# Softmax denominators of two attentions inverted as 128x8 by way of a DRAM scratch

**Profiler page.** The page is one execution under the profiler, slowest core; times in us unless marked ns, Lnnn a source line. Parts: engine busy times, 40 slices in busy tenths (PEclk is TensorE's granted clock), DMA queues, the critical chain, the costliest instruction groups (busy, mean ns, idle before and its releaser), DMA issues.

```text
span 2337.5 us, 42084 instructions; the slowest of 8 cores (2317.9 to 2337.5 us)
## 1 busy us (share of the span) xinstructions
PE 2116.1 (91%) x13605; PEld 833.1 (36%) x13605; DVE 1212.1 (52%) x2054; ACT 1350.6 (58%) x1401; POOL 524.2 (22%) x953
## 2 busy tenths in 40 slices
PE   3779999997899999999899999999987889999996
PEld 1323332223344444444422222222223334444442
DVE  3367777757674355114444555554536677435213
ACT  2258888873584334203388999998993466017402
POOL 2114445445431120003100000000005562121002
PEclk9899999989999999999999999999998899999998
DMA  8131111141467641220223333233221356732236
GB/s 196 32 68 42 47 44 43 50 166 41 135 223 255 203 112 65 68 77 19 28 68 87 88 90 94 84 92 88 73 47 40 113 175 212 244 123 75 80 99 216
DMA packets 161067, 239.70 MB, mean 103 GB/s; under 512 B 40436, under 2 KB 86292, under 8 KB 160856
## 3 DMA queue, kind: packets, MB, share of 16 engines
q1 hardware_dynamic: 115992, 180.87, 25.4%
q0 software_dynamic: 44864, 56.13, 9.8%
HBM read 184.76 MB, written 41.94 MB: 97 GB/s over the span
## 4 chain that ended last, share of the span: by engine, by line
PE 66%; DVE 9%; ACT 9%; issue 8%; POOL 4%; DMA 2%; DVEq 0%; ACTq 0%; SPq 0%; POOLq 0%
PE psA L1225 11%; PE psA L1267 8%; PE psB L1267 8%; PE psB L1834 5%; PE psB L1225 5%; ACT pbuf L2113 5%; PE psA L777 4%; PE psA L1883 4%; PE psB L1895 3%; PE psB L1907 3%; PE psB L815 2%; ACT pbuf L1018 2%; PE psA L336 2%; PE psA L730 2%; PE psB L829 1%
## 5 line engine op out<-in xcount | busy, mean ns | idle before, releaser
L2113 ACT ACTIVATE pbuf<-psA,negb 128x1024 bf16<-128x1024 f32 x512 | 537.7, 1129 | 38.3 <-PE psA L1883 32.1
L1018 ACT ACTIVATE pbuf<-psA,nb 128x1024 bf16<-128x1024 f32 (+1 forms) x320 | 296.4, 989 | 68.2 <-PE psA L777 67.1
L1225 PE MATMUL psA<-xT,wb 128*128 128x512 bf16 x1408 | 316.4, 382 | 12.2 <-ACT hbuf L1523 6.3
L1267 PE MATMUL psA<-wb,hbuf 128*128 128x512 bf16 x896 | 232.4, 379 | 0.5 <-DVE s_ss L1479 0.5
L1267 PE MATMUL psB<-wb,hbuf 128*128 128x512 bf16 x896 | 231.9, 379 | 0.0
L1883 PE MATMUL psA<-qpair,kpair 64*128 64x512 bf16 x1024 | 200.8, 387 | 14.2 <-ACT pbuf L2113 12.5
L1225 PEld LDWEIGHTS psA<-xT,wb 128*128 128x128 bf16 x1408 | 137.4, 98 | 178.5 <-issue 20.2
L1895 PE MATMUL psB<-pbuf,v_km 128*64 128x512 bf16 x1024 | 194.6, 387 | 0.6 <-ACT pbuf L2113 0.6
L702 POOL DMA_DIRECT2D rB<-rdn x256 | 133.1, 527 | 179.1 <-DVE rdn L962 176.4
L940 DVE TENSOR_SCALAR pbuf<-pbuf 128x1024 bf16<-128x1024 bf16 (+1 forms) x320 | 128.7, 406 | 83.8 <-ACT pbuf L1018 83.1
L1225 PE MATMUL psB<-xT,wb 128*128 128x512 bf16 x640 | 146.3, 382 | 3.8 <-ACT hbuf L1523 3.8
(11 more groups left out here) (248 smaller groups left out, 3016.8 us busy)
## 6 DMA issues: line engine op xcount, KB each, us to landing
wb<-wq_scr SPq DMA_DIRECT2D x144, 256.0 KB, 2.6
wq_scr<-wb POOLq DMA_DIRECT2D x128, 256.0 KB, 4.6
wraw<-w1t SPq DMA_DIRECT2D x32, 512.0 KB, 5.0
wraw<-w2t SPq DMA_DIRECT2D x32, 512.0 KB, 5.2
al_wf<-wupt SPq DMA_DIRECT2D x64, 256.0 KB, 3.0
al_wf<-wdnt SPq DMA_DIRECT2D x64, 256.0 KB, 2.9
wraw<-wupt SPq DMA_DIRECT2D x32, 512.0 KB, 5.2
wraw<-wdnt SPq DMA_DIRECT2D x32, 512.0 KB, 4.8
```

The source lines that it names most:

```text
L1018: e.activation(k.pbuf[it.e % NP0][:].rearrange("p (h c) -> p h c", c=512)[:, :, it.off:512], slot.rearrange("p (h c) -> p h c", c=512)[:, ...
L1225: mm = e.matmul(ff_pair(k, hc)[:, th * 512:(th + 1) * 512], f.wb[(p * 64 + 2 * hg + c // 4) % NW][:, (c % 4) * 256 + hx * 128:(c % 4) * 25 ...
L1267: return e.matmul(ff_bank(k, tt), f.hbuf[:, hc * 1024 + tt * 128:hc * 1024 + (tt + 1) * 128], w[:, (hc % 2) * 512:(hc % 2 + 1) * 512], sta ...
L2113: e.activation(k.pbuf1[n % NP1][:], k.psA[:, (n % 2) * 1024:(n % 2 + 1) * 1024], AF.Exp, scale=1.0, bias=k.negb[j % 2][:]).then_inc(k.s["a ...
```

**Timings so far.**

- time, median of 2 runs (us): 2339.32 (2337.52 to 2341.11)
- profiled execution: time, span of its slowest core (us): 2339.2, 2337.5
- share of the span busy: PE, ACT, DVE, POOL: 91%, 58%, 52%, 22%
- first attention, reciprocals start (us): 159.4 to 527.5, 64 of them, 946 ns each
- second attention, reciprocals start (us): 1192.8 to 1749.7, 64 of them, 945 ns each
- window 159 to 529: PE, ACT, DVE, POOL busy (us of 370): 344.0, 298.4, 271.7, 170.5
- window 1193 to 1750: PE, ACT, DVE, POOL busy (us of 557): 524.0, 517.4, 285.6, 23.2
- granted TensorE clock in these windows: 0.97, 0.99

**Reference program.**

```python
# x: (8, 2048, 1024), float32
x = x + layernorm(L0_attn(layernorm(x)))   # causal, 16 heads, latent q/kv, rope, scores clipped at +-80
x = x + layernorm(L0_ffn(layernorm(x)))    # 8-bit fixed point, 1024 -> 4096 -> 1024
x = x + layernorm(L1_attn(layernorm(x)))   # full attention, 16 heads of 64
x = x + layernorm(L1_ffn(layernorm(x)))    # ternary, rms-normalised, 1024 -> 4096 -> 1024

# L0_attn, after the projections
scores = jnp.clip(jnp.einsum('bhqd,bhkd->bhqk', Q, K), -80.0, 80.0)
scores = jnp.where(causal, scores, -jnp.inf)
weights = jax.nn.softmax(scores / jnp.sqrt(jnp.float32(d_qk)), axis=-1)
attn = jnp.einsum('bhqk,bhkd->bhqd', weights, V)
# L1_attn
attn = jax.nn.softmax(scores.astype(jnp.float32), axis=-1)
ctx = jnp.einsum('bhqk,bhkd->bhqd', attn, v)
```

**Modification.** The strip is copied out of PSUM in one 128x256 copy. Then one row of each of its 4 groups goes to DRAM (`draw`, 1024 numbers), is read back as 128x8 (`dsum`), inverted there (`dinv`: GpSimd by a power of -1 in the first attention, VectorE by a reciprocal in the second), stored to DRAM (`dscr`), and read back by two DMAs, each of which repeats 512 numbers over 64 partitions of `rB`. So a block has 5 DMAs in place of 8, and 4 of the landings come one after the other. In the first attention GpSimd waits for each landing itself; the multiply of block g-1 stands behind the first DMA of block g, and the strip is copied ahead of the block's values. In the second the four steps are spread over the block's step slots. The waits elsewhere are renumbered to match.

```diff
@@ -617,6 +619,27 @@
     if kc % 2 == 0 or kc == 1:
         return []
     return [it.e - x for x in range(3 if kc == 3 else 1, -1, -1)]
+
+
+def den_rows(k, g, den):
+
+    return dict(out=k.draw[g % 2].rearrange("(q c) -> q c", c=256), in_=den[0:128:32, :])
+
+
+def den_gather(k, g, dst):
+
+    return dict(out=dst[:], in_=k.draw[g % 2].rearrange("(p c) -> p c", c=8))
+
+
+def den_store(k, g, src):
+
+    return dict(out=k.dscr[g % 2].rearrange("(p c) -> p c", c=8), in_=src[:])
+
+
+def den_spread(k, g, dst, h):
+
+    return dict(out=dst[h * 64:(h + 1) * 64, :],
+                in_=k.dscr[g % 2][h * 512:(h + 1) * 512].partition_broadcast(64))
 
 
 def l0_sync(e, k):
...
@@ -692,19 +715,37 @@
                 in_=k.h["w_o"].rearrange("(k p) m -> p k m", p=128)).then_inc(k.s["w_o"], 16)
 
 
-    for g in range(32):
-        e.wait_ge(k.s["v_r0"], 2 * g + 2)
-        if g >= 2:
-            e.wait_ge(k.s["g_nm"], g - 1)
-        for q in range(4):
-            for half in range(2):
-                row = 64 * (q // 2) + 32 * half
-                e.dma_start(out=k.rB0[g % 2][row:row + 32, (q % 2) * 256:(q % 2 + 1) * 256],
-                            in_=k.rdn0[g % 2][32 * q:32 * q + 32, :]).then_inc(k.s["d_rb0"], 16)
-        e.wait_ge(k.s["d_rb0"], 128 * (g + 1))
+    def scale(g):
+        e.wait_ge(k.s["d_rb0"], 32 * (g + 1))
         e.wait_ge(k.s["v_c0"], g + 1)
         e.tensor_tensor(k.attn[:, g * 512:(g + 1) * 512], k.acc0[g % 2][:], k.rB0[g % 2][:], ALU.mult
                         ).then_inc(k.s["g_nm"], 1)
+
+    for g in range(32):
+        e.wait_ge(k.s["v_r0"], g + 1)
+        if g >= 2:
+            e.wait_ge(k.s["d_den"], 16 * (g - 1))
+        e.dma_start(**den_rows(k, g, k.rdn0[g % 2])).then_inc(k.s["d_row"], 16)
+        if g:
+            scale(g - 1)
+        e.wait_ge(k.s["d_row"], 16 * (g + 1))
+        if g >= 2:
+            e.wait_ge(k.s["g_inv"], g - 1)
+        e.dma_start(**den_gather(k, g, k.dsum[g % 2])).then_inc(k.s["d_den"], 16)
+        e.wait_ge(k.s["d_den"], 16 * (g + 1))
+        if g >= 2:
+            e.wait_ge(k.s["d_inv"], 16 * (g - 1))
+        e.tensor_tensor(k.dinv[g % 2][:], k.dsum[g % 2][:], k.mone[:, 0:8], ALU.pow).then_inc(k.s["g_inv"], 1)
+        e.wait_ge(k.s["g_inv"], g + 1)
+        if g >= 2:
+            e.wait_ge(k.s["d_rb0"], 32 * (g - 1))
+        e.dma_start(**den_store(k, g, k.dinv[g % 2])).then_inc(k.s["d_inv"], 16)
+        e.wait_ge(k.s["d_inv"], 16 * (g + 1))
+        if g >= 2:
+            e.wait_ge(k.s["g_nm"], g - 1)
+        for h in range(2):
+            e.dma_start(**den_spread(k, g, k.rB0[g % 2], h)).then_inc(k.s["d_rb0"], 16)
+    scale(31)
 
 
 def l0_pre_bank(k, x):
...
@@ -957,9 +996,8 @@
             return
         e.wait_ge(k.s["t_on0"], it.e + 1)
         if g >= 2:
-            e.wait_ge(k.s["d_rb0"], 128 * (g - 1))
-        c = (part - 1) * 128
-        e.reciprocal(k.rdn0[g % 2][:, c:c + 128], k.psB[:, 1024 + c:1152 + c]).then_inc(k.s["v_r0"], 1)
+            e.wait_ge(k.s["d_row"], 16 * (g - 1))
+        e.tensor_copy(k.rdn0[g % 2][:], k.psB[:, 1024:1280]).then_inc(k.s["v_r0"], 1)
 
     units = {u.at: u for u in k.l0u}
     for it in items:
...
@@ -967,18 +1005,14 @@
             fill(it)
             continue
         clamp(it)
-        for x in todo:
-            norm(*x)
-        todo = []
         if it.e >= LAG0 and steps[it.e - LAG0].last:
             done = steps[it.e - LAG0]
+            norm(done, 1)
             norm(done, 0)
-            norm(done, 1)
-            todo = [(done, 2)]
         if it.e + 1 in units:
             unit(units[it.e + 1])
-    for part in range(3):
-        norm(steps[-1], part)
+    norm(steps[-1], 1)
+    norm(steps[-1], 0)
 
 def l0_scalar(e, k):
     rstd, nmr = k.small["ln0_rstd"], k.small["ln0_nmr"]
...
@@ -1624,7 +1658,8 @@
         parts = []
         for g in ended:
             parts.append((g, 0))
-            todo += [(g, 1), (g, 2)] + [None] * 8 + [(g, 3), (g, 4)]
+            todo += [(g, 1), None, None, (g, "gather"), None, None, (g, 2), None, None, (g, "spread"), None, None,
+                     (g, 3), (g, 4)]
         if todo and not ended:
             x = todo.pop(0)
             parts += [x] if x else []
...
@@ -1734,23 +1769,35 @@
             src = k.h["wdnt"][c * 128:(c + 1) * 128, q * 512:(q + 1) * 512]
         e.dma_start(out=k.alw[i % 2][:], in_=src).then_inc(k.s[f"al{i % 2}"], 16)
 
-    def spread(g):
-
-        e.wait_ge(k.s["v_rc"], 2 * g + 2)
-        if g:
-            e.wait_ge(k.s["v_nr"], g)
-        for q in range(4):
-            for half in range(2):
-                row = 64 * (q // 2) + 32 * half
-                e.dma_start(out=k.rB[row:row + 32, (q % 2) * 256:(q % 2 + 1) * 256],
-                            in_=k.rden[32 * q:32 * q + 32, :]).then_inc(k.s["d_rb"], 16)
+    def spread(g, part):
+
+        if part == 1:
+            e.wait_ge(k.s["v_rc"], g + 1)
+            if g >= 2:
+                e.wait_ge(k.s["d_den1"], 16 * (g - 1))
+            e.dma_start(**den_rows(k, g, k.rden)).then_inc(k.s["d_row1"], 16)
+        elif part == "gather":
+            e.wait_ge(k.s["d_row1"], 16 * (g + 1))
+            if g >= 2:
+                e.wait_ge(k.s["v_inv"], g - 1)
+            e.dma_start(**den_gather(k, g, k.dsum[g % 2])).then_inc(k.s["d_den1"], 16)
+        elif part == 2:
+            e.wait_ge(k.s["v_inv"], g + 1)
+            if g >= 2:
+                e.wait_ge(k.s["d_rb"], 32 * (g - 1))
+            e.dma_start(**den_store(k, g, k.dinv[g % 2])).then_inc(k.s["d_inv1"], 16)
+        elif part == "spread":
+            e.wait_ge(k.s["d_inv1"], 16 * (g + 1))
+            if g:
+                e.wait_ge(k.s["v_nr"], g)
+            for h in range(2):
+                e.dma_start(**den_spread(k, g, k.rB, h)).then_inc(k.s["d_rb"], 16)
 
     piece(0)
     piece(1)
     for n, parts in enumerate(l1_norms_at()):
         for g, part in parts:
-            if part == 2:
-                spread(g)
+            spread(g, part)
         i = l1_piece_at(n)
         if i is not None and i + 2 < 128:
             piece(i + 2)
...
@@ -2003,17 +2050,21 @@
             if g:
                 e.wait_ge(k.s["v_at"], g)
             e.tensor_copy(k.acc1[:], k.psB[:, 0:512]).then_inc(k.s["v_cp"], 1)
-        elif part <= 2:
+        elif part == 1:
             e.wait_ge(k.s["t_on"], 16 * (g + 1))
             if g:
-                e.wait_ge(k.s["d_rb"], 128 * g)
-            c = (part - 1) * 128
-            e.reciprocal(k.rden[:, c:c + 128], k.psB[:, 512 + c:640 + c]).then_inc(k.s["v_rc"], 1)
+                e.wait_ge(k.s["d_row1"], 16 * g)
+            e.tensor_copy(k.rden[:], k.psB[:, 512:768]).then_inc(k.s["v_rc"], 1)
+        elif part == 2:
+            e.wait_ge(k.s["d_den1"], 16 * (g + 1))
+            if g >= 2:
+                e.wait_ge(k.s["d_inv1"], 16 * (g - 1))
+            e.reciprocal(k.dinv[g % 2][:], k.dsum[g % 2][:]).then_inc(k.s["v_inv"], 1)
         elif part == 3:
-            e.wait_ge(k.s["d_rb"], 128 * (g + 1))
+            e.wait_ge(k.s["d_rb"], 32 * (g + 1))
             e.wait_ge(k.s["v_cp"], g + 1)
             e.tensor_tensor(k.acc1[:], k.acc1[:], k.rB[:], ALU.mult).then_inc(k.s["v_nr"], 1)
-        else:
+        elif part == 4:
 
             e.wait_ge(k.s["v_nr"], g + 1)
             e.tensor_scalar(k.attn1[:, j * S + b * 512: j * S + (b + 1) * 512], k.acc1[:],
```

More of the change, by code:

```diff
@@ L88 @@
 SEMS = ("c_set c_ld w0_ld a_lnx v_xq t_tp v_tp t_pre v_pre v_kr w_at v_p t_pv v_r0 v_c0 "
-        "w_o t_o b_ld v_b a_b t_b t_up v_up a_up t_dn wq0 wq1 wq2 wq3 wq4 wq5 v_q1 q2 wb0 "
-        "wb1 l1b_ld w_v t_lv al0 al1 w_lo ob_ld t_af t_rm st_x t_s a_e t_pv1 "
+        "w_o t_o b_ld v_b a_b t_b t_up v_up a_up t_dn v_q1 q2 "
+        "l1b_ld w_v t_lv al0 al1 w_lo ob_ld t_af t_rm st_x t_s a_e t_pv1 "
         "v_cp v_rc v_at t_f v_f v_sq v_mm v_m2 g_nb g_rt g_one v_ab w_q wr0 wr1 wr2 wr3 wl0 wl1 wl2 "
@@ L95 @@
         "v_ps v_pa g_pp g_pn a_pn v_xa v_xs v_xg g_q g_ln a_tp v_ob g_ob v_al g_lt a_t1 a_lv v_nr v_qb t_on d_rb g_nm t_on0 "
-        "t_fl a_fl v_fl d_rb0").split()
+        "t_fl a_fl v_fl d_rb0 d_row d_den d_inv g_inv v_inv d_row1 d_den1 d_inv1").split()
 def allocate(nc, k):
@@ L129, in allocate @@
     k.ones64 = R.take("ones64", 128, 64, BF16)
+    k.dsum = [R.take(f"dsum{i}", 128, 8, F32) for i in range(2)]
+    k.dinv = [R.take(f"dinv{i}", 128, 8, F32) for i in range(2)]
     whole = R.at
@@ L170, in allocate @@
     k.rB0 = [R.take(f"rB0{i}", 128, 512, F32) for i in range(2)]
-    k.rdn0 = [R.take(f"rdn0{i}", 128, 256, F32) for i in range(2)]
+    k.rdn0 = [R.take(f"den0{i}", 128, 256, F32) for i in range(2)]
     R = Region(nc, mid, mid2)
@@ L257, in allocate @@
     k.atot = R.take("atot", 1, 4, F32)
-    k.rden = R.take("rden", 128, 256, F32)
+    k.rden = R.take("den1", 128, 256, F32)
     R = Region(nc, mid, mid2)
@@ L329, in post_tensor @@
             e.wait_ge(k.s["v_c0"], 32)
-            e.wait_ge(k.s["v_r0"], 64)
```

(7 more changed lines are left out.)

**Estimate beforehand.** The prediction took both attentions to run close to TensorE's limit, with its wait for the strip of denominators what counts. It summed 2339 - 12 - 6 + 15 + 2 = 2338 us, range 2318 to 2375 us.

**After the run.** The changed kernel took 2387.85 us (median of 11 runs) against 2347.34 us for the kernel before (10 runs). The profiled execution has a span of 2381.2 us on its slowest core, against 2337.5 us before.

A forecast was written before the change was run, and what follows sets the result against it.

The forecast's parts named there:

- GpSimd just keeps up: First attention, empty queues: a block takes GpSimd about 10 to 11.5 us, and one comes every 11.5 us on average.
- The power: GpSimd's chain per block, first attention: the inversion was counted at 0.7 us.
- the first DMA's landing: GpSimd's chain per block, first attention: 1.8 us was counted for a small transfer.
- the spread's: GpSimd's chain per block, first attention: some 2.6 us was counted for the 256 KB spread.
- The last head pair: First attention under the load of x: one block's chain takes 20 to 25 us; about 10 us lost.
- the end: End of the first attention: GpSimd is late for the norm that follows, some 5 us more lost.
- The gain that went missing: Strip freed over 1 us earlier ends nearly all TensorE waits for it: 12 us gained in second attention, 6 in first.
- the other side: First attention: GpSimd's chain 13.5 us, 32 blocks take 432 us instead of 368, giving 2395 us; over 2% slower: 0.12.

**Why the prediction was wrong.**

The main cause first: GpSimd's chain for one block of the first attention (the transfers of the denominators, each of which it waits for, the power and the scaling) grew from about 7 us (the shortest time between two scalings before was 6.8 us) to 12.3 us, against the 11.5 us that TensorE needs for a block on average, so that GpSimd, which is busy 47% of the time there (160 to 460 us) and 23% of the whole span, set the pace of the first attention. The kernel before with nothing but three idle powers in that chain, which made it 12.4 us a block, took 2384.41 us against 2337.23, a ratio of 1.0203; the change itself has 1.0164. With the power of the change replaced by a multiply, 1.5 us a block less, the ratio was 1.0054, and with the same steps in an order that overlaps two blocks' landings, 9.6 us a block, it was 1.0101.

**The time.** I forecast 2338 us with a range of 2318 to 2375 us, no change that matters. It took 2387.85 us against 2347.34, ratio 1.0164, about 39 us more.

**"GpSimd just keeps up" is the step that failed.** I summed its chain to 10 to 11.5 us a block and set it against 11.5 us. It measured 12.3 us in the median. The power was taken as 0.7 us, from a row with 128x1; on 128x8 it took 1.67 us, and the DMA behind it started only 0.61 us after its end, which I had not counted. I left the scaling out; it waits for the spread, and its 1.26 us run ahead of the gather and hold it up. One term was too large: I added the first DMA's landing (1.8 us) and the spread's (2.6 us), but they run side by side, and from the start of the first DMA to the scaling only 2.9 us pass. The other small landings fit, 2.0 and 1.7 us against 1.8 assumed. A chain that has to fit under 11.5 us has no room for an estimate with an upper end of exactly that.

**Where the time went.** Medians of the eight cores, in us: the first seven head pairs (first strip to the 28th), the last head pair (28th to 32nd), and from there to GpSimd's last scaling.

| | first seven | last | to the last scaling |
|---|---|---|---|
| before | 318.4 | 50.7 | 7.9 |
| the change | 333.4 | 70.2 | 20.3 |
| the change with a third buffer for the values | 322.2 | 63.0 | 37.1 |
| the change with the load of x spread out | 331.3 | 65.2 | 23.1 |
| the change with a multiply for the power | 309.2 | 61.6 | 18.3 |
| the change with two blocks' landings overlapped | 318.0 | 63.3 | 18.8 |
| before with three idle powers a block | 343.8 | 61.9 | 16.9 |

A miss of 0.8 us a block cost 15 us in the first seven pairs; that is less than 0.8 us times 28, as this stretch leaves out the very first block, which is short, and its 27 intervals are 11.8 us on average before. In the last pair it cost more: two landings of 6 to 7 us under the load of x fell on a chain with no slack, and two of its blocks took 16.4 and 25.5 us. Behind the last strip the longer latency of one block adds 12 us. In this kernel a late transfer costs most of its lateness, since the chain has no slack in which to make it up.

**The average hid the short blocks.** I compared the chain with 11.5 us, the average. With 4, 8, 12 and 16 steps the strips of the kernel before came 5.2, 10.7, 14 and 16.8 us apart. With the overlapped order (9.6 us a block, under the average) VectorE still waited 19.4 us for scalings up to 475 us, in 11 places of at most 2.6 us.

**The last head pair.** I did see that the load of x would lengthen the landings there, and gave it 10 us, and 5 us for the end; they measured 20 and 12 us. The mechanism is there (TensorE idle for 15.8 us, its granted clock at 0.50 from 500 to 566 us), but as a cause by itself it does not hold: with a third buffer the clock was 0.85 and 0.95 from 520 us on and the last strip came 18 us earlier, and the kernel still took 2383.75 us, a ratio of 1.0188; with the load of x spread out it took 2379.95 us, 1.0183. Both mostly moved the place where TensorE waits.

**The gain that went missing.** I counted 18 us for the strip being free earlier, 12 in the second attention and 6 in the first. TensorE's waits for the strip did go, 7.3 us in the first attention and 14.4 in the second. In the first attention the gain is real but was covered: with a multiply for the power the first seven pairs took 309.2 us against 318.4 before, 9 us less; how much of it is the strip and how much the work that the change takes off VectorE was not separated. In the second attention it is nearly absent. With the change there alone the kernel took 2339.76 us against 2339.24: the copies of the values came 3 us closer together and the last scaling 2 us later behind them (559.6 us in all in place of 560.5), with TensorE waiting 4.6 us for the values instead of the strip. Why 10 us fewer of TensorE's waits are worth only 3 us was not tested. ScalarE, which was busy 517.4 of 557 us there, is the likely limit, but that is argued and not shown.

**What was right, and what was luck.** One sentence on the other side had the mechanism: GpSimd's chain longer than TensorE's block, at 13.5 us, with 2395 us. It was given 0.12 together with every other way to over 2% slower. Its closeness to 2387.85 us is in part luck: the chain measured 12.3 us and not 13.5, and the gain of 18 us that it counts did not show; its own numbers, 64 us more and 18 us gained, add up to 2385 us.

**What stays open.** The new order with the spread-out load took 2355.18 us, a ratio of 1.0058, where the kernel before with the spread-out load had 0.9959. Of these 25 us, 10 to 12 are the longer latency behind the last block, and 13 are in the last head pair, 52.3 us against 39.5. The granted clock from 500 to 520 us was 0.50 to 0.93 on its eight cores, against 1.00 on seven of eight; what made it lower was not tested.

**What to carry to other kernels.**

Add up the serial chain of the engine that mostly waits and issues, with its own operations in the sizes they will have, and compare it with the time of one turn of the loop, and of the shortest turns where they differ: an engine that is idle half of the time can be the bottleneck if its waits stand one behind the other, and its busy share doesn't tell. Where the sum comes within a tenth of the turn, as 10 to 11.5 us did against 11.5, don't count on it to fit. A deeper buffer then only moved the wait (ratio 1.0188), while a shorter chain (1.0054) and landings that overlap (1.0101) gave time back. The Trainium skill, DMA: Bandwidth & Descriptors, in its section Rules for kernel authors, advises to issue a DMA early, do compute and wait for its semaphore late; the runs here agree, 9.6 us a block against 12.1 for the same steps.

**What the runs showed of the hardware.**

- A power on GpSimd took 0.57 to 0.67 us on 128x1 and 1.67 us on 128x8, while a multiply on 128x8 took 0.19 us: with eight columns it is the power and not the instruction that costs.
- A small transfer issued by GpSimd right behind the 256 KB spread landed later than elsewhere. The 4 KB store of the strip's rows to DRAM took 2.7 us in that place and 1.9 us ahead of the spread, and the 4 KB read back took 2.5 us in that place and 2.0 us elsewhere. The store of the 128x8 inverses, 128 rows of 32 bytes, took 1.7 us. The Trainium skill, DMA: Bandwidth & Descriptors, section Anatomy of one DMA, puts the fixed cost of a transfer issued by GpSimd at about 2.0 us; the landings away from the spread, 1.7 to 2.0 us, agree.
- Starting the 8 MB load of x at once, not spread over a head pair, cost the kernel before 10 us (ratio 0.9959 with it spread). It shows in the granted clock from 500 to 520 us, 0.50 to 0.61 on seven of eight cores against 1.00 on seven of eight, while VectorE's wait for the scaling was only 2.3 us.
